# Two chained recurrences: loads packed into three larger transfers, the opening reordered, the comparison moved

**Trace summary.** The page is one execution under the profiler, slowest core; times in us unless marked ns, Lnnn a source line. Parts: engine busy times, 40 slices in busy tenths (PEclk is TensorE's granted clock), DMA queues, the critical chain, the costliest instruction groups (busy, mean ns, idle before and its releaser), DMA issues.

```text
span 87.3 us, 4880 instructions; the slowest of 8 cores (84.2 to 87.3 us)
## 1 busy us (share of the span) xinstructions
PE 76.5 (88%) x2060; PEld 68.8 (79%) x2060; DVE 62.7 (72%) x333; ACT 64.3 (74%) x339; POOL 0.3 (0%) x5
## 2 busy tenths in 40 slices
PE   4767999998996999999699999699999979999951
PEld 2267988997796998999689989699899868998840
DVE  1011225898999777879887788978778987788981
ACT  2401244999998798998699989788999868788850
POOL 1000000000000000000000000000000000000000
PEclk9999999999999999999999999999999999999998
DMA  0887000000000000000000000000000000021011
GB/s 8 236 205 266 15 0 0 8 0 11 4 8 0 0 8 0 8 0 8 0 11 4 8 0 8 0 0 8 0 8 0 8 0 8 5 70 60 8 64 56
DMA packets 1750, 2.41 MB, mean 28 GB/s; under 512 B 192, under 2 KB 1216, under 8 KB 1728
## 3 DMA queue, kind: packets, MB, share of 16 engines
q1 hardware_dynamic: 1440, 1.77, 6.9%
q10 hardware_dynamic: 288, 0.33, 1.5%
HBM read 1.58 MB, written 0.52 MB: 24 GB/s over the span
## 4 chain that ended last, share of the span: by engine, by line
ACT 36%; DVE 34%; PE 18%; DMA 5%; issue 4%
PE acc L215 15%; DVE gated L478 14%; ACT h L432 10%; DVE mixed L483 8%; ACT gate L361 7%; ACT h L340 5%; ACT acc L334 5%; ACT squares L369 5%; DMA x_sb<-x_dram 5%; PE mixed L215 3%; DVE slopes L500 2%; ACT gate L359 2%; DVE z L474 2%; DVE moves L529 1%; DVE partly L515 1%
## 5 line engine op out<-in xcount | busy, mean ns | idle before, releaser
L215 PE MATMUL acc<-h,wh_sb 128*64 128x64 f32 x704 | 29.6, 228 | 0.5 <-issue 0.4
L215 PE MATMUL acc<-h,w1h_sb 128*64 128x64 f32 x576 | 24.7, 228 | 4.9 <-DVE h L532 2.6
L215 PEld LDWEIGHTS acc<-h,w1h_sb 128*64 128x64 f32 x576 | 19.7, 137 | 9.8 <-ACT h L432 5.7
L215 PE MATMUL acc<-z,w1z_sb 128*64 128x64 f32 x672 | 27.0, 223 | 0.1
L215 PEld LDWEIGHTS acc<-h,wh_sb 128*64 128x64 f32 x704 | 25.1, 141 | 1.2 <-DMA wh_sb<-wh_dram 0.6
L215 PEld LDWEIGHTS acc<-z,w1z_sb 128*64 128x64 f32 x672 | 23.3, 138 | 0.3 <-issue 0.2
L478 DVE TENSOR_TENSOR gated<-gate,z 128x64 f32<-128x64 f32 x80 | 14.7, 223 | 7.8 <-ACT gate L361 7.2
L361 ACT ACTIVATE gate<-acc 128x64 f32<-128x64 f32 x70 | 11.9, 224 | 3.7 <-PE acc L215 3.6
L334 ACT ACTIVATE acc<-xw 128x128 f32<-128x128 f32 x43 | 12.3, 286 | 2.9 <-PE acc L215 2.8
L432 ACT ACTIVATE h<-mixed 128x64 f32<-128x64 f32 x62 | 11.1, 224 | 4.1 <-DVE mixed L483 0.3
L483 DVE TENSOR_TENSOR mixed<-leaked,gated 128x64 f32<-128x64 f32 x72 | 13.1, 228 | 0.0
(11 more groups left out here) (53 smaller groups left out, 37.7 us busy)
## 6 DMA issues: line engine op xcount, KB each, us to landing
out_dram<-out_cols SPq DMA_DIRECT2D x3, 128.0 KB, 2.0
wx_sb<-wx_dram SPq DMA_DIRECT2D x1, 256.0 KB, 4.1
wh_sb<-wh_dram SPq DMA_DIRECT2D x1, 256.0 KB, 5.7
w1z_sb<-w1z_dram SPq DMA_DIRECT2D x1, 256.0 KB, 6.6
w1h_sb<-w1h_dram SPq DMA_DIRECT2D x1, 256.0 KB, 6.8
x_sb<-x_dram ACTq DMA_DIRECT2D x1, 192.0 KB, 5.9
x_sb<-x_dram SPq DMA_DIRECT2D x1, 192.0 KB, 6.3
x_sb<-x_dram ACTq DMA_DIRECT2D x1, 132.0 KB, 4.3
```

The lines of the kernel that those rows point to most:

```text
L215: last = nc.tensor.matmul(out[TILE * j:TILE * (j + 1)], w[:, c, o * P + TILE * j:o * P + TILE * (j + 1)], rows, start=start, stop=False, s ...
```

**Old kernel.**

- time, median of 3 runs: 88.39 us (88.2 to 89.01)
- profiled execution: 89.04 us, span of its slowest core 87.3 us
- spans of the 8 cores: 84.2 to 87.3 us
- busy: PE, DVE, ACT: 88%, 72%, 74% of the span
- chain that ended last: ACT 36%, DVE 34%, PE 18%, DMA 5%, issue 4%
- loads, KB and us from issue to landing: wx 256, 4.1; wh 256, 5.7; w1z 256, 6.6; w1h 256, 6.8; x 132, 4.3; x 192, 5.9; x 192, 6.3
- stores (128 KB), issue to landing: 2.0 us

**Reference program.**

```python
def _L0(x, h0, Wx, Wh, b):                       # x (4, 512, 256), h0 (4, 256)
    xw = einsum('ntd,dh->nth', x, Wx) + b
    step: h = tanh(xw_t + h @ Wh)                # over the 512 time steps
def _L1(h0, z, W, b, alpha):
    Wh, Wz = W[:, :D], W[:, D:]
    step: gate = sigmoid(h @ Wh.T + z_t @ Wz.T + b)
          h = tanh(h * (1 - alpha) + gate * z_t)
x = x + _L0(x, cond, Wx, Wh, b)
x = x + _L1(cond, x, W, b, alpha)
```

**Change tried.** The seven loads of x and weights become four: steps 5, 6, 7 with the vectors and Wx (904 floats a partition) and steps 2, 3, 4 with W1z on SyncE's queue, steps 0, 1 with Wh (3 KB a partition) on ScalarE's, and W1h as before. TensorE multiplies step 6, then 5, then 7 ahead of the first recurrent product; step 0 ahead of the second; step 1 ahead of step 0's recurrent product; and steps 2, 3, 4 together behind it. ScalarE writes the seeds (`seed0`) behind the gates and the early tanh of a step instead of ahead of them, and the seed of the first full step. In the last sweep the comparison's copy moves into the branch for another sweep, `find_farthest(0)` moves a step ahead, the last output addition goes ahead of the second comparison, and ScalarE's last step of the first recurrence moves into the branch.

```diff
+X_PARTS = (5, 6, 7), (0, 1), (2, 3, 4)
...
-            sp.dma_start(wx_sb[:, :, :], wx).then_inc(wx_loaded, DMA_INC)
-            sp.dma_start(wh_sb[:, :, :], wh).then_inc(wh_loaded, DMA_INC)
-            sp.dma_start(x_part(x_sb, 5, 8), x_part(x, 5, 8)).then_inc(x_loaded[2], DMA_INC)
-            sp.dma_start(w1z_sb[:, :, :], w1z).then_inc(w1z_loaded, DMA_INC)
+            sp.dma_start(parts[0][:, :], first).then_inc(first_loaded, DMA_INC)
+            sp.dma_start(parts[2][:, :], third).then_inc(third_loaded, DMA_INC)
             sp.dma_start(w1h_sb[:, :, :], w1h).then_inc(w1h_loaded, DMA_INC)
...
-            pe.wait_ge(x_loaded[5], DMA_INC)
-            pe.wait_ge(wx_loaded, DMA_INC)
-            multiply_x(5)
+            pe.wait_ge(first_loaded, DMA_INC)
             multiply_x(6)
-            pe.wait_ge(wh_loaded, DMA_INC)
+            multiply_x(5, halves=True)
+            multiply_x(7)
+            pe.wait_ge(second_loaded, DMA_INC)
             pe.wait_ge(xw_ready, 1)
             recur0(-2, 0)
-            pe.wait_ge(x_loaded[7], DMA_INC)
-            multiply_x(7)
-            multiply_x(0, 2)
-            pe.wait_ge(xw_ready, 2)
+            multiply_x(0)
+            pe.wait_ge(xw_ready, 3)
             recur0(-1, NC)
-            pe.wait_ge(x_loaded[2], DMA_INC)
-            multiply_x(2, 2)
-            for t in range(BEGUN):
+            multiply_x(1)
+            pe.wait_ge(h0_fed, 1)
+            recur0(0)
+            pe.wait_ge(third_loaded, DMA_INC)
+            multiply_x(2)
+            for t in range(1, BEGUN + 1):
+                pe.wait_ge(z_ready, t)
+                if t == 2:
+                    pe.wait_ge(xw_ready, 6)
+                multiply_z(t - 2, alone=True)
                 pe.wait_ge(h0_fed, t + 1)
                 recur0(t)
...
-            act.dma_start(x_part(x_sb, 0, 2), x_part(x, 0, 2)).then_inc(x_loaded[5], DMA_INC)
-            act.dma_start(x_part(x_sb, 2, 5), x_part(x, 2, 5)).then_inc(x_loaded[7], DMA_INC)
+            act.dma_start(parts[1][:, :], second).then_inc(second_loaded, DMA_INC)
...
-                if t < BEGUN - 1:
-                    act.wait_ge(h0_fed, t + 2)
-                    if t < 3:
-                        act.wait_ge(xw_ready, 5 + t // 2)
-                    seed0(t + 2)
                 for c in range(NC):
                     act.wait_ge(summed_z, NC * t + c + 1)
                     open_gate(t - 1, c, biased=True)
                 if t >= 1:
                     early_tanh1(t - 2)
-            act.wait_ge(bias1_spread, 1)
+                if t < BEGUN - 1:
+                    act.wait_ge(h0_fed, t + 2)
+                    if t == 0:
+                        act.wait_ge(xw_ready, 6)
+                    seed0(t + 2)
+                if t == BEGUN - 2:
+                    act.wait_ge(bias1_spread, 1)
+                    act.wait_ge(gate_ready, gates(FULL - 2))
+                    seed1(FULL)
             act.wait_ge(gate_ready, gates(FULL - 1))
             seed1(FULL + 1)
             step0(BEGUN, NC * (BEGUN + AHEAD)).then_inc(h0_known, 1)
+            early_tanh1(FULL - 1)
             seed0(BEGUN + 1).then_inc(h0_fed, 1)
-            early_tanh1(FULL - 1)
...
                     if u == LAST + STEPS - 3:
                         difference(0)
-                        dve.wait_ge(checked, 1)
-                        keep_starts0()
-            find_farthest(0)
+                    if u == LAST + STEPS - 2:
+                        find_farthest(0)
             count_small(0)
             dve.wait_ge(h1_last, NC * SWEEPS)
-            difference(1)
             dve.wait_ge(z_kept, STEPS)
             nc.vector.tensor_tensor(out_cols[:, STEPS - 1, :, :], out_cols[:, STEPS - 1, :, :], ends1[:, :, :], ALU.add).then_inc(out_added, 1)
+            difference(1)
             find_farthest(1)
```

More of the change, by code:

```diff
@@ L34, with two_recurrences @@
 DMA_INC = 16
-def place(k):
-    return (k + AHEAD) % STEPS
-def two_recurrences(nc, x, wx, wh, w1h, w1z, out):
+X_PARTS = (5, 6, 7), (0, 1), (2, 3, 4)
+def two_recurrences(nc, first, second, third, w1h, out):
     fp32 = mybir.dt.float32
@@ L55, in sem @@
             return ctx.enter_context(nc.semaphore(name))
-        wx_sb = sb("wx_sb", [P, NC, D])
-        wh_sb = sb("wh_sb", [P, NC, D])
+        parts = [sb(name, _SHAPES[name]) for name in ("first", "second", "third")]
+        x_cols, weights = {}, []
+        for i, steps in enumerate(X_PARTS):
+            end = VECTORS * (i == 0)
+            for k in steps:
+                begin, end = end, end + NC * CHUNKS
+                x_cols[k] = parts[i][:, begin:end].rearrange("p (c r) -> p c r", c=NC)
+            weights.append(parts[i][:, end:end + NC * D].rearrange("p (c d) -> p c d", c=NC))
+        wx_sb, wh_sb, w1z_sb = weights
         w1h_sb = sb("w1h_sb", [P, NC, D])
[L60 to L63, removed]
+        later_x = parts[2][:, 0:len(X_PARTS[2]) * NC * CHUNKS].rearrange("p (k c r) -> p k c r", c=NC, r=CHUNKS)
+        bias0_cols, bias1_cols, alpha_cols, cond_cols = (parts[0][:, i * NC:(i + 1) * NC] for i in range(4))
         idle = sb("idle", [P, FILL], mybir.dt.bfloat16)
@@ L116, in sum0 @@
             return acc0[t % 2][:, 0:NC * CHUNKS]
-        x_banks = {5: mixed[:, 0, :], 6: acc0[0], 7: acc0[1], 0: mixed[:, 1, :], 2: acc1[0][:, 0, :], 4: acc1[0][:, 1, :]}
+        x_banks = {6: acc0[0], 7: acc0[1], 0: acc1[1][:, 0, :], 1: acc1[0][:, 1, :], 2: acc1[0][:, 0, :]}
         def x_product(k, steps):
+            if k == 5:
+                return mixed[:, :, 0:CHUNKS].unsqueeze(1)
             return x_banks[k][:, 0:steps * NC * CHUNKS].rearrange("p (k o r) -> p k o r", k=steps, o=NC)
[L124 to L131, removed]
+        first_loaded, second_loaded, third_loaded = sem("first_loaded"), sem("second_loaded"), sem("third_loaded")
         w1h_loaded = sem("w1h_loaded")
@@ L220, in whole_product, with multiply_x @@
                 return nc.tensor.matmul(out, w[:, c, o * P:(o + 1) * P], rows, start=False, stop=False, skip_group_check=True)
-            def multiply_x(k, steps=1):
+            def multiply_x(k, halves=False):
                 for o in range(NC):
                     for c in range(NC):
-                        last = product(x_product(k, steps)[:, :, o, :], x_cols[:, place(k):place(k) + steps, c, :], wx_sb, c, o, start=o == c == 0)
-                last.then_inc(x_multiplied, 1)
+                        if k == 2:
+                            last = product(x_product(k, 3)[:, :, o, :], later_x[:, :, c, :], wx_sb, c, o, start=o == c == 0)
+                        else:
+                            last = product(x_product(k, 1)[:, 0, o, :], x_cols[k][:, c, :], wx_sb, c, o, start=c == 0 and (o == 0 or halves))
+                    if halves or o == NC - 1:
+                        last.then_inc(x_multiplied, 1)
             def recur0(t, halves=None, multiply=product):
@@ L284, in _ @@
                 fill(mixed[:, o, :])
-            pe.wait_ge(x_loaded[5], DMA_INC)
-            pe.wait_ge(wx_loaded, DMA_INC)
-            multiply_x(5)
+            pe.wait_ge(first_loaded, DMA_INC)
             multiply_x(6)
-            pe.wait_ge(wh_loaded, DMA_INC)
+            multiply_x(5, halves=True)
+            multiply_x(7)
+            pe.wait_ge(second_loaded, DMA_INC)
             pe.wait_ge(xw_ready, 1)
             recur0(-2, 0)
-            pe.wait_ge(x_loaded[7], DMA_INC)
-            multiply_x(7)
-            multiply_x(0, 2)
-            pe.wait_ge(xw_ready, 2)
+            multiply_x(0)
+            pe.wait_ge(xw_ready, 3)
             recur0(-1, NC)
-            pe.wait_ge(x_loaded[2], DMA_INC)
-            multiply_x(2, 2)
-            for t in range(BEGUN):
+            multiply_x(1)
[8 more added lines that the diff above has]
+                multiply_z(t - 2, alone=True)
                 pe.wait_ge(h0_fed, t + 1)
                 recur0(t)
[L302 to L311, removed]
             pe.wait_ge(z_ready, FULL + 2)
-            multiply_z(FULL, alone=True)
+            multiply_z(FULL)
             pe.wait_ge(w1h_loaded, DMA_INC)
@@ L346, in step0_halves @@
                     if t == -AHEAD:
-                        act.wait_ge(x_multiplied, 1)
+                        act.wait_ge(x_multiplied, 2 + c)
                     else:
                         act.wait_ge(summed0, NC * (t + AHEAD))
-                    tanh = nc.scalar.activation(state0(t)[:, c, :], sums[:, c * CHUNKS:(c + 1) * CHUNKS], ACT.Tanh, bias=bias0_cols[:, c:c + 1])
+                    tanh = nc.scalar.activation(state0(t)[:, c, :], sums[c], ACT.Tanh, bias=bias0_cols[:, c:c + 1])
                     if t < -1:
@@ L381, in seed1 @@
                 nc.scalar.activation(acc1[u % 2][:, :, 0:CHUNKS], bias1[:, :, :], ACT.Copy)
-            act.dma_start(x_part(x_sb, 0, 2), x_part(x, 0, 2)).then_inc(x_loaded[5], DMA_INC)
-            act.dma_start(x_part(x_sb, 2, 5), x_part(x, 2, 5)).then_inc(x_loaded[7], DMA_INC)
```

(61 more changed lines are left out.)

**Predicted.** It took the loads, then TensorE, to set the opening's pace and the last store the end. Later start +0.3, opening -0.2, ScalarE's earlier tanh -0.1 and end -0.55 gave about -0.6 us: 87.8 us, from 86.7 to 88.9.

**After the run.** New time over old: 1.0225, so slower.

The changed kernel takes 90.33 us (median of 4 runs, 89.97 to 90.44) against 88.3 us before on the same chip: a ratio of 1.0225, 95% interval 1.0174 to 1.0276. It is slower by 2.0 us, with an interval that leaves out 1.

What follows compares the result with a forecast made beforehand.

Steps and rivals of the forecast that it cites:

- a gain at the end: End of the kernel: the copy's removal and the earlier last output addition, with the last store following it, together save 0.55 us.
- Start 0.3 us later: Opening loads: TensorE's first product, at 5.07 us before, starts 0.3 us later because more must land.
- Rows get longer, which helps: Opening loads: the first transfer's longer rows help its landing; no separate size given.
- The strongest way to the other side: Opening: first transfer lands 1 us later, TensorE stays slow through the three-step block; costs 2.1 us, gives 89.3 us.
- 1.3 us earlier to step 0's recurrent product: Opening on TensorE: a covered 0.44 us wait and one block of some 0.9 us moved behind the recurrence save 1.3 us.
- Three blocks where one stood, 1.1 us more: Behind step 0's recurrence: steps 2 to 4 multiplied together, three blocks of 0.54 us instead of one, cost 1.1 us more.
- The copy's removal gives 0.17 us: Last steps: removing the 0.23 us copy, which delayed a step's gate, saves about 0.17 us.
- The last addition starts 0.4 us earlier, and the last store sets the end: End: last output addition starts at 84.24 instead of 84.68 us; the last store follows and sets the end, gaining 0.4 us.

**Why the prediction was wrong.**

It said 87.8 us (86.7 to 88.9), mainly by a gain at the end; the kernel took 90.33 us, 2.0 us more than before. The main cause is the place of the second transfer (384 KB, steps 0 and 1 with Wh): issued on ScalarE's queue at the moment when the first (452 KB, steps 5 to 7 with Wx) goes out on SyncE's, it is served beside it, and TensorE's first product, which needs the whole first transfer, came at 6.91 us in the mean of the cores instead of 4.57. With the second transfer alone moved behind the first on SyncE's queue the first product came at 4.85 us and the kernel took 87.79 us against 88.19 us before.

- **"Start 0.3 us later": mis-sized, and the step that failed.** The forecast saw the 384 KB on the other queue and named them, yet priced only the growth of the needed bytes from 388 to 452 KB. What counts is what shares the DMA engines until the last needed byte is there: 452 + 384 = 836 KB, and more (1.26 MB in the mean of the cores, against 0.66 MB before, at about 250 GB/s in both). The start moved by 2.34 us. With the second transfer behind the first on one queue it moved by 0.28 us, so the price of 0.3 us fits a first transfer with nothing beside it on the other queue, and leaves out what was sent there. Before, both queues began with what the first product needs (132 and 256 KB); after, only one of them does. The Trainium skill, page "DMA: Bandwidth & Descriptors", section "Queues, rings and completion order", says that each DMA engine takes turns between the queues that have work for it, packet by packet. The trace agrees: with both queues busy all 0.39 MB of the second transfer had moved when the first was whole, on the slowest core at 7.67 us.
- **"Rows get longer, which helps": not shown.** The first transfer cut into two with rows half as long left the first product at 7.39 us and the kernel at 90.55 us, against 6.91 and 90.33 us. That pair of runs neither shows a gain of long rows nor blames them.
- **The strongest way to the other side was right in its first half.** It named a first transfer that lands later, with TensorE staying at its slow rate through the block of three steps, and gave 89.3 us; by its own terms (88.39 + 2.1 - 0.55) it comes to 89.9 us. The transfer came later than that (2.34 us in the mean against 1 us). The rate did not stay slow through the block: its 16 matmuls of 192 columns took 1.47 us on the slowest core, where three blocks at 0.9 us would be 2.7 us.
- **"1.3 us earlier to step 0's recurrent product": half of that in the mean.** From the first product to step 0's recurrent product the slowest core before took 7.74 us and the slowest core after 6.14 us; the mean of the eight gained 0.62 us. With the second transfer behind the first the mean gained 1.2 us (5.22 against 6.45 us), close to the forecast. So the second transfer's place cost here too, 0.6 us: in the changed kernel TensorE had idled for 3.05 us in the mean before its first product, against 0.99 us, and its third block of 16 matmuls still took 1.06 to 1.07 us on all eight cores, against one of them. On one core of the changed kernel the profile tells the clock: its granted clock (the share of the full clock that the chip allowed) was 0.50, which is 1.2 GHz, from 8 to 11 us, with 1.07 us for 16 matmuls, and 1.00, which is 2.4 GHz, from 11.4 us on, with 0.69 us. A second core shows the same; on the other six the row gives 1.00 at both rates in this stretch and does not tell them apart.
- **"Three blocks where one stood, 1.1 us more": too much.** The way from step 0's recurrent product to the first full step grew by 0.41 us. On the slowest cores the next recurrent product came 2.28 us behind step 0's instead of 1.73 us, and the steps after it took 5.77 instead of 5.96 us.
- **"The copy's removal gives 0.17 us": about right in kind, too little in size.** The way from the first full step to the last tanh shrank by 0.36 us in the mean, of which 0.24 us lie at the step that had the copy: on the slowest cores its tanh came 1.93 us after the one before it, and comes 1.68 us after it now. The other 0.12 us lie at the first full step.
- **"The last addition starts 0.4 us earlier, and the last store sets the end": half right.** The addition did start 0.39 us behind the last tanh instead of 0.80. But the span did not end earlier with it: in the mean of the cores it is 2.92 us now from the addition to the end of the span and was 2.60 us, while on every core the end comes 1.57 to 1.61 us behind the start of the decision on another sweep, before as after. In the changed kernel the end follows the decision, whose start moved by 0.07 us against the tanh. Before, it lay 0.71 to 0.73 us behind the landing of the last store on every core as well, so that trace alone could not tell which of the two set it; after, this is 0.74 to 0.96 us. This is read from the traces and was not tested by a run of its own.

With the loads cut up as before (steps 5 to 7 together) and everything else of the change kept, the kernel took 88.28 us, the same as before within its interval (0.9967 to 1.0045). So the rest of the change neither made the loss nor, with those loads, gave a gain that can be measured: the slowest core's first product came at 6.71 us there. With all loads on one queue it gave 0.4 us (87.79 against 88.19 us, ratio 0.9901 to 0.9979).

**What to carry to other kernels.**

When the first work waits for a transfer, count what all queues have in flight until its last byte, not its own bytes: in this kernel a second queue did no harm where both began with what is needed first (88.28 us, and 87.79 us with one queue), and cost 2.5 us where it began with what is needed later. Put such a load behind the first on the same queue; here that was a matter of one line. Before crediting an earlier last store, see in the trace whether the end follows the store or the branch on a computed value.

**What the runs showed of the hardware.**

Two transfers issued together on two queues, of 452 and 384 KB, landed within 0.22 us of each other on seven of eight cores; with the smaller behind the larger on one queue the first landed 1.6 to 2.9 us ahead.

Order on one queue does not keep the bytes behind a transfer from moving before it is whole: with all loads on one queue, 0.89 MB had moved on the slowest core when the first 452 KB were whole (0.63 to 0.97 MB over the cores), and the first product came at 4.06 to 6.13 us; with nothing behind, at 3.81 to 4.79 us. These bytes took little of the first transfer's time, 0.41 us in the mean and no more than the spread of the cores: from the first packet on the queue moved 268 GB/s in the mean of the cores with loads behind, and 188 GB/s with none. The Trainium skill, "DMA: Bandwidth & Descriptors", section "Why a DMA increments its semaphore by 16 and not by 1", says that the up to 16 engines of a transfer finish independently; bytes of later transfers moved before the first is whole agree with that, though no view here shows the single engines.
